# Four stacked graph layers on one core: SBUF tiles of gates and exponentials replaced by writes in place in PSUM, three GpSimd passes given to VectorE, new PSUM banks

**Trace summary.** The page is one execution under the profiler, slowest core; times in us unless marked ns, Lnnn a source line. Parts: engine busy times, 40 slices in busy tenths (PEclk is TensorE's granted clock), DMA queues, the critical chain, the costliest instruction groups (busy, mean ns, idle before and its releaser), DMA issues.

```text
span 1233.0 us, 23104 instructions
## 1 busy us (share of the span) xinstructions
PE 1074.1 (87%) x7424; PEld 967.1 (78%) x7424; DVE 1067.9 (87%) x3080; ACT 837.8 (68%) x2023; POOL 982.7 (80%) x1148
## 2 busy tenths in 40 slices
PE   1788999999999899998999899998999989999962
PEld 1678887888888788888878888888888887888952
DVE  4367999999899888988999888998899899898863
ACT  3355776767677766767767777777677767767653
POOL 5367888888888889888888988888888888888752
PEclk9999999999999999999999999999999999999976
DMA  6000011001111100111110111111011111000000
GB/s 175 26 18 1 27 35 36 25 11 36 35 36 35 36 15 21 35 36 36 35 35 2 35 35 35 35 35 32 5 35 35 35 36 35 26 9 26 10 9 17
DMA packets 69142, 38.10 MB, mean 31 GB/s; under 512 B 2336, under 2 KB 68384, under 8 KB 69024
## 3 DMA queue, kind: packets, MB, share of 16 engines
q1 hardware_dynamic: 69024, 36.59, 10.3%
HBM read 28.19 MB, written 8.39 MB: 30 GB/s over the span
## 4 chain that ended last, share of the span: by engine, by line
DVE 44%; PE 22%; POOL 17%; issue 11%; DMA 3%; ACT 2%; DVEq 0%; SPq 0%; POOLq 0%
DVE ST L819 8%; PE banks L1093 5%; PE banks L1094 4%; PE banks L1095 4%; DVE X L996 4%; POOL DN L392 3%; POOL RS L406 2%; DMA ADJT<-in_adjT 2%; DVE MV L825 2%; DVE HLR L956 2%; PE banks L1105 2%; DVE FH L1020 2%; DVE NM L823 2%; DVE EX L1026 2%; PE banks L1099 2%
## 5 line engine op out<-in xcount | busy, mean ns | idle before, releaser
L563 ACT ACTIVATE XH<-X,NR,RS 128x128 f32<-128x128 f32 x384 | 155.2, 482 | 85.6 <-POOL BI L424 50.7
L1093 PE MATMUL banks<-SH,WHI 128*128 128x256 f32 x576 | 173.7, 302 | 7.0 <-issue 5.5
L1094 PE MATMUL banks<-SL,WHI 128*128 128x256 f32 x576 | 165.8, 288 | 0.0
L1095 PE MATMUL banks<-SH,WLO 128*128 128x256 f32 x576 | 165.6, 287 | 0.0
L1093 PEld LDWEIGHTS banks<-SH,WHI 128*128 128x128 f32 x576 | 110.3, 191 | 14.8 <-issue 14.5
L819 DVE BATCH_NORM_STATS2 ST<-X 128x6 f32<-128x128 f32 x512 | 111.3, 279 | 3.3
L406 POOL TENSOR_TENSOR RS<-VE,MHALF 128x4 f32<-128x4 f32 x96 | 105.7, 1101 | 7.5
L1094 PEld LDWEIGHTS banks<-SL,WHI 128*128 128x128 f32 x576 | 110.2, 191 | 0.0
L1095 PEld LDWEIGHTS banks<-SH,WLO 128*128 128x128 f32 x576 | 110.0, 191 | 0.0
L1093 PE MATMUL banks<-H1H,WHI 128*128 128x512 f32 x128 | 55.0, 429 | 43.3 <-issue 28.3
L1099 PE MATMUL banks<-EYE,XH 128*128 128x128 f32 x384 | 56.2, 282 | 38.6 <-ACT XH L563 38.6
(11 more groups left out here) (190 smaller groups left out, 4261.1 us busy)
## 6 DMA issues: line engine op xcount, KB each, us to landing
X<-in_x SPq DMA_DIRECT2D x32, 256.0 KB, 4.1
ADJ<-in_adj SPq DMA_DIRECT2D x32, 256.0 KB, 4.4
ADJT<-in_adjT SPq DMA_DIRECT2D x32, 256.0 KB, 3.0
out<-OUT SPq DMA_DIRECT2D x32, 256.0 KB, 3.2
X<-in_split_w SPq DMA_DIRECT2D x2, 512.0 KB, 6.6
ROWV<-in_rows SPq DMA_DIRECT2D x1, 513.5 KB, 5.7
X3M<-in_split_w SPq DMA_DIRECT2D x1, 512.0 KB, 7.4
OUT<-in_split_w SPq DMA_DIRECT2D x1, 512.0 KB, 8.2
```

The costliest lines, as they stand in the source:

```text
L563: last = aa(dst[:, j], src[:, j], func, scale=scale[:, j:j + 1], bias=bias[:, j:j + 1])
L1093: mm(o, wh, hi, start=start, stop=False)
L1094: mm(o, wh, lo, start=False, stop=False)
L1095: return mm(o, wl, hi, start=False, stop=stop)
```

**Starting point.**

| | before |
|---|---|
| VectorE busy, whole span | 1067.9 us (87%) |
| TensorE busy, whole span | 1074.1 us (87%) |
| GpSimd busy, whole span | 982.7 us (80%) |
| ScalarE busy, whole span | 837.8 us (68%) |
| chain that ended last, by engine | VectorE 44%, TensorE 22%, GpSimd 17%, issue 11% |
| one step (start of `xc`, L917, 706.24 us, to the next, 741.80 us) | 35.56 us |
| VectorE passes of 128 x 512, mean: L970, L901, L1009 | 679, 674, 682 ns |
| VectorE passes, mean: L1015, L1020, L907 | 1104, 1064, 1046 ns |
| `xc`, two passes: L917, L918 | 474, 471 ns |
| GpSimd passes, mean: L462 `h1L`, L468 `at`, L473 `h2L`, L504 `x3m` | 1283, 1277, 1649, 1041 ns |

**Task.**

```python
h = relu(layernorm(x)); x = x + L0(h, adj)   # normalised graph convolution
h = relu(layernorm(x)); x = x + L1(h, adj)   # conv1 + conv2 (17 taps), messages exp(-dist)*adj, GRU
h = relu(layernorm(x)); x = x + L2(h, adj)   # attention split in left, self, right; layernorm
h = relu(layernorm(x)); x = x + L3(h, adj)   # gate*f_hom + (1-gate)*f_het, elu
# the ends of L1 and L3:
r, z = sigmoid(gi_r + gh_r), sigmoid(gi_z + gh_z)
nn = tanh(gi_n + r * gh_n); L1 = (1 - z) * nn + z * h
out = gate * f_hom + (1 - gate) * f_het; L3 = elu(out)
```

**Patch.** Results that ScalarE or VectorE wrote to SBUF tiles are written over their PSUM source: the tanh of the r gate and of nn, both exponentials, the mean half of conv2, the GRU difference, the gate of layer 3 and the exponential of elu (this one into bank 1, where r and the heterophily term have their place too). The copy of the heterophily term and ScalarE's scaled copy of `y0` go; VectorE reads PSUM. `h1L`, `h2L` and `at` move from GpSimd to VectorE, `x3m` goes (1 is taken off the layernorm's bias once, and `x3` clamps at -1). `xc` becomes one pass. `x1` becomes four passes of 128 x 128. Banks change, and with them the waits of TensorE.

```diff
 
 
-BANKS = {"conv2": 0, "u0": 7, "y0": 3, "cvM": 2, "h1T": 6, "conv1": 5, "msg": 6,
-         "sT": 3, "dist": 5, "nmp": 5, "gruT": 4, "h2T": 1, "sim": 2, "ctx": 6, "h3T": 5,
-         "g3": 5, "hg": 1, "fhom": 5, "hlA": 3, "hlB": 6, "r": 1, "z": 2, "hn": 3, "in": 4}
+BANKS = {"conv2": 0, "u0": 7, "y0": 7, "cvM": 3, "h1T": 6, "conv1": 5, "msg": 6,
+         "sT": 6, "dist": 5, "nmp": 5, "gruT": 4, "h2T": 6, "sim": 2, "ctx": 6, "h3T": 5,
+         "g3": 5, "hg": 1, "fhom": 5, "hlA": 3, "hlB": 6, "ex": 1, "r": 1, "z": 2, "hn": 3, "in": 4}
 
...
-                if b:
-                    at(b)
                 if d:
                     lnb(d)
                 if a:
                     xb(a)
-                if c:
-                    h2L(c)
                 if d:
                     rs3(d)
                 if a:
...
                     di(c)
                     dl(c)
-                if a:
-                    h1L(a)
                 if c:
                     hsd(c)
-                if d:
-                    x3m(d)
                 if a:
...
                 scaled(FH, bank("fhom"), DN[:, g.slot, 8:12]).then_inc(a_fh, 1)
 
-            def hete(g):
-                act.wait_ge(pe_hg, g.n + 1)
-                aa(HET[:], pair_wide("hg", D), ACT.Copy).then_inc(a_het, 1)
-
             def gate(g):
-                act.wait_ge(v_gp, g.n + 1)
-                aa(GP[:], GP[:], ACT.Tanh, scale=0.5).then_inc(a_gate, 1)
+                act.wait_ge(v_mix01, g.n * 2 + 1)
+                aa(gate_half(), gate_half(), ACT.Tanh, scale=0.5).then_inc(a_gate, 1)
 
             def ex(g):
                 act.wait_ge(v_mix, g.n + 1)
-                aa(EX[:], FH[:], ACT.Exp).then_inc(a_ex, 1)
+                aa(bank("ex"), FH[:], ACT.Exp).then_inc(a_ex, 1)
 
...
                 if e:
                     fh(e)
-                    hete(e)
                 if b:
...
                     h2Te(c)
                     h2H(c)
-                if a:
-                    yd(a)
                 if c:
...
                     low_parts()
                     tap_sums()
-                dve.wait_ge(a_yd, g.n + 1)
+                dve.wait_ge(pe_y0, g.n + 1)
+                dve.wait_ge(p_rs[0], g.n + 1)
                 dve.wait_ge(p_xb, g.n + 1)
-                vv.tensor_tensor(X1[:, s], X1[:, s], XB[:], ALU.add).then_inc(v_x1, 1)
+                for j in range(G):
+                    last = vv.scalar_tensor_tensor(X1[:, s, j], bank("y0")[:, j], DN[:, s, 4 + j:5 + j], XB[:, j],
+                                                   ALU.mult, ALU.add)
+                last.then_inc(v_x1, 1)
 
...
                 vv.tensor_tensor(SL[:, 0], parity(C1, 1), SH[:, 0].bitcast(F32), ALU.subtract)
                 vv.tensor_tensor(SL[:, 1:3], CD[:], SH[:, 1:3].bitcast(F32), ALU.subtract).then_inc(v_c1L, 1)
+
+            def h1L(g):
+                dve.wait_ge(a_h1T, g.n + 1)
+                dve.wait_ge(a_h1H, g.n + 1)
+                vv.tensor_tensor(H1L[:, g.slot], bank("h1T"), H1H[:, g.slot].bitcast(F32),
+                                 ALU.subtract).then_inc(v_h1L, 1)
+
+            def h2L(g):
+                dve.wait_ge(a_h2T, g.n + 1)
+                dve.wait_ge(a_h2H, g.n + 1)
+                vv.tensor_tensor(H2L[:], bank("h2T"), H2H[:].bitcast(F32), ALU.subtract).then_inc(v_h2L, 1)
+
+            def at(g):
+
+                dve.wait_ge(a_exp, g.n + 1)
+                vv.tensor_tensor(AT[:], bank("dist"), ADJT[:, g.slot], ALU.mult).then_inc(v_at, 1)
 
...
 
                 dve.wait_ge(a_m, g.n + 1)
-                vv.tensor_tensor(XCP[:].rearrange("p g (i t) -> p g i t", t=2),
-                                 H1T[:, g.slot].rearrange("p g (i t) -> p g i t", t=2),
-                                 MS.unsqueeze(3).to_broadcast([128, G, HALF, 2]), ALU.add).then_inc(v_xm, 1)
+                vv.tensor_tensor(XCP[:], halves_of(H1T[:, g.slot]),
+                                 mean_half().unsqueeze(1).to_broadcast([128, 2, G, HALF]), ALU.add).then_inc(v_xm, 1)
 
             def xc(g):
 
                 dve.wait_ge(pe_conv2, g.n + 1)
                 dve.wait_ge(v_xm, g.n + 1)
-                x = XCP[:].rearrange("p g (i t) -> p t g i", t=2)
-                parts = whole("conv2").rearrange("p (t g i) -> p t g i", t=2, g=G)
-                vv.scalar_tensor_tensor(x[:, 0], parts[:, 0], CW[:, 2:3], x[:, 0], ALU.mult, ALU.add)
-                vv.scalar_tensor_tensor(x[:, 1], parts[:, 1], CW[:, 2:3], x[:, 1], ALU.mult,
-                                        ALU.add).then_inc(v_xc, 1)
+                vv.scalar_tensor_tensor(whole("conv2"), whole("conv2"), CW[:, 2:3],
+                                        XCP[:].rearrange("p t g i -> p (t g i)"), ALU.mult, ALU.add).then_inc(v_xc, 1)
 
             def xcL(g):
                 dve.wait_ge(a_xcH, g.n + 1)
-                vv.scalar_tensor_tensor(XCL[:], XCP[:], 0.0, XCH[:].bitcast(F32), ALU.max,
+                vv.scalar_tensor_tensor(halves_of(XCL), conv2_halves(), 0.0, halves_of(XCH).bitcast(F32), ALU.max,
                                         ALU.subtract).then_inc(v_xcL, 1)
 
             def ni(g):
 
                 dve.wait_ge(a_q2, g.n + 1)
                 dve.wait_ge(a_r, g.n + 1)
-                vv.scalar_tensor_tensor(Q2[:], TR[:], 1.0, Q2[:], ALU.add, ALU.mult).then_inc(v_rq, 1)
+                vv.scalar_tensor_tensor(Q2[:], bank("r"), 1.0, Q2[:], ALU.add, ALU.mult).then_inc(v_rq, 1)
                 dve.wait_ge(v_rq, g.n + 1)
-                vv.tensor_tensor(Q2[:], bank("in"), Q2[:], ALU.add).then_inc(v_ni, 1)
+                vv.tensor_tensor(bank("in"), bank("in"), Q2[:], ALU.add).then_inc(v_ni, 1)
 
             def dh(g):
 
                 dve.wait_ge(a_nn, g.n + 1)
-                vv.tensor_tensor(DH[:], H1T[:, g.slot], Q2[:], ALU.subtract).then_inc(v_dh01, 1)
+                vv.tensor_tensor(bank("hn"), H1T[:, g.slot], bank("in"), ALU.subtract).then_inc(v_dh01, 1)
                 dve.wait_ge(a_z, g.n + 1)
                 dve.wait_ge(v_dh01, g.n * 2 + 1)
-                vv.scalar_tensor_tensor(DH[:], TZ[:], 1.0, DH[:], ALU.add, ALU.mult).then_inc(v_dh01, 1)
+                vv.scalar_tensor_tensor(DH[:], TZ[:], 1.0, bank("hn"), ALU.add, ALU.mult).then_inc(v_dh01, 1)
                 dve.wait_ge(v_dh01, g.n * 2 + 2)
-                vv.scalar_tensor_tensor(DH[:], DH[:], 0.5, Q2[:], ALU.mult, ALU.add).then_inc(v_dh, 1)
+                vv.scalar_tensor_tensor(DH[:], DH[:], 0.5, bank("in"), ALU.mult, ALU.add).then_inc(v_dh, 1)
 
...
             def de(g):
                 dve.wait_ge(a_sim, g.n + 1)
-                vv.tensor_tensor(DE[:], EE[:], ADJT[:, g.slot], ALU.mult).then_inc(v_de, 1)
+                vv.tensor_tensor(DE[:], bank("sim"), ADJT[:, g.slot], ALU.mult).then_inc(v_de, 1)
 
...
             def x3(g):
                 dve.wait_ge(p_lnb, g.n + 1)
-                vv.scalar_tensor_tensor(X3[:, g.slot % 2], CH[:], 0.0, X2[:, g.slot % 2], ALU.max,
+                vv.scalar_tensor_tensor(X3M[:, g.slot % 2], CH[:], -1.0, X2[:, g.slot % 2], ALU.max,
                                         ALU.add).then_inc(v_x3, 1)
 
             def bn3(g):
                 dve.wait_ge(v_x3, g.n + 1)
-                stats(3, g, X3[:, g.slot % 2]).then_inc(v_bn[3], 1)
+                stats(3, g, X3M[:, g.slot % 2]).then_inc(v_bn[3], 1)
 
             def h3L(g):
                 dve.wait_ge(a_h3H, g.n + 1)
                 vv.tensor_tensor(H3L[:], bank("h3T"), H3H[:].bitcast(F32), ALU.subtract).then_inc(v_h3L, 1)
 
             def gp(g):
-                dve.wait_ge(a_het, g.n + 1)
-                vv.tensor_tensor(GP[:], pair_wide("hg", 2 * D)[:, :, D:2 * D], row("L3_gnn_b_t"), ALU.add).then_inc(v_gp, 1)
+                dve.wait_ge(pe_hg, g.n + 1)
+                vv.tensor_tensor(gate_half(), gate_half(), row("L3_gnn_b_t"), ALU.add)
+                dve.wait_ge(a_fh, g.n + 1)
+                vv.tensor_tensor(FH[:], FH[:], het_half(), ALU.subtract).then_inc(v_mix01, 1)
 
             def mix(g):
 
-                dve.wait_ge(a_fh, g.n + 1)
-                dve.wait_ge(a_het, g.n + 1)
-                vv.tensor_tensor(FH[:], FH[:], HET[:], ALU.subtract).then_inc(v_mix01, 1)
                 dve.wait_ge(a_gate, g.n + 1)
-                dve.wait_ge(v_mix01, g.n * 2 + 1)
-                vv.scalar_tensor_tensor(FH[:], GP[:], 1.0, FH[:], ALU.add, ALU.mult).then_inc(v_mix01, 1)
+                vv.scalar_tensor_tensor(FH[:], gate_half(), 1.0, FH[:], ALU.add, ALU.mult).then_inc(v_mix01, 1)
                 dve.wait_ge(v_mix01, g.n * 2 + 2)
-                vv.scalar_tensor_tensor(FH[:], FH[:], 0.5, HET[:], ALU.mult, ALU.add).then_inc(v_mix, 1)
+                vv.scalar_tensor_tensor(FH[:], FH[:], 0.5, het_half(), ALU.mult, ALU.add).then_inc(v_mix, 1)
 
             def out_(g):
 
                 dve.wait_ge(a_ex, g.n + 1)
-                dve.wait_ge(p_x3m, g.n + 1)
```

(144 more changed lines are left out.)

**Effect.** Slower: a run takes 2.7% more time than it did.

The changed kernel took 1270.7 us (median of four executions, 1265.3 to 1278.11), the kernel before 1238.03 us beside it: ratio 1.0273, 95% interval 1.0226 to 1.0319. The change made the kernel slower, in the place and by nearly the amount forecast (1275). The profiled execution is the slowest of the four (1278.11 us); its span is 1276.2 us.

The account below looks back on a forecast made before the run. VectorE was taken as nearly always busy in the 35.56 us step. Bank 1's 3.6 us more, less 2.1 saved and 0.4 back, gave 1.1 us a step, 38 us over 34 steps: 1275 us, between 1225 and 1320.

Parts of the forecast that it names:

- Step 1: Bank 1, end of out_ to start of xc: gruH's new wait makes about 1.5 us some 5.1, 3.6 us more a step.
- Step 2: VectorE's passes: PSUM operands and xc save time, at, h2L and x1 add some; 2.1 us a step go, h1L aside.
- six passes: VectorE's two elu passes, z gate, L1015, L1020 and L907: 7.5 us become 4.1 with a PSUM operand.
- Step 3: x3's wait for GpSimd's layernorm passes, 1.75 us a step: shrinks little, 0.4 us back.
- The sum: Whole step: net 1.5 us slower, 0.4 us back, so 1.1 us a step; 38 us over 34 full steps.

**Why the prediction was right.**

**The cause.** The exponential of elu was put into bank 1 of PSUM, which gruH (the first matmuls of the GRU) writes first in the next step, so gruH waits for out_, the last reader of the exponential. Behind gruH stand the transposes on which h1L, VectorE's first pass, depends. With the exponential alone back in SBUF, and gruH no longer waiting for its last reader, the kernel took 1164.4 us; with it in bank 1 it took 1270.7 us. That one placement costs 106 us and turns a change that is worth 6% into a loss of 2.7%. The same wait added alone to the kernel before made 1366.9 us of 1239.2 (one execution).

**Step 1: a new serial piece between the last and the first pass of VectorE's step.** Forecast: some 5.1 us from the end of out_ to the start of xc, 4.4 us of it until h1L may start, where there had been 1.5 us. Right in kind and low in size. In the trace h1L started 6.15 us behind the end of out_ and xc 6.76 us (724.88 to 731.64). The 1.5 us was read from one step; the mean of the steady steps before the change is 0.74 us. The forecast took gruH's duration from the kernel before, where the granted clock is 1.0. After the new idle time of TensorE, 1.40 us, the granted clock is 0.5 (1.2 GHz) for most of gruH, whose matmuls then start 0.43 us apart and not 0.23. With TensorE kept busy by six useless matmuls in the gap, the clock stayed at 1.00, h1L started 4.44 us behind out_, the forecast's number, the step fell from 37.55 to 35.90 us and the kernel took 1234.8 us. The clock, which the prediction left out, is 36 of the 106 us. The Trainium skill, page "TensorE: Matmul & The Clock Gate", section "A second HAM failure mode: psum-queue depth-cycling", tells of a kernel that cycles through PSUM banks and idles briefly between groups of matmuls, by which the clock swings between its two levels. This trace agrees in the swing, with 1.0 and 0.5 in turn in each step, behind one idle time of 1.40 us.

**Step 2: what VectorE saves.** Forecast: six passes fall from 7.5 to 4.1 us a step, since they get a PSUM operand, and net of all additions, h1L too, 1.4 us go. The six passes did fall to 4.1 us (677 to 688 ns each), but the net saving was 3.0 us (33.5 to 30.5 us a step), so this term was too small by 1.6 us. What it left out is mostly passes that the change doesn't touch. With GpSimd's busy time down from 763 to 501 us in 900, one of the small SBUF passes behind deg's reduction (PW<-DEG) fell from 951 to 162 ns, and with the other small ones that is some 1.8 us a step by their durations. Against it stand 0.7 us lost in c1L's first pass (448 to 1190 ns) and x1, whose four passes cost some 0.4 us more than the one before and not 0.25. The rest, some 0.7 us, is small terms that no run separates.

The rule behind the forecast, that a pass with both inputs in SBUF is slow and one with a PSUM operand fast, is only half of it. In the kernel before, DE<-EE,ADJT had two SBUF inputs and took 679 ns. With the exponential back in SBUF, OUT went from 688 to 1600 ns, but EX<-EX,X3M took 681 ns, as little as from PSUM (688). What parts the two in the trace is which engine starts first: EX started together with GpSimd's DL pass, and DL took 1.83 us for 1.27; OUT started while DL ran, and ended 0.55 us behind it. In the kernel before, PW<-DEG took 1.01 us when it started behind GpSimd's HSD or X3M pass, with which it ended, and 156 ns in the step in which it started as that pass came to its end (564.19 us). So the elu pass on EX owed its 1.42 us to when it ran as much as to where its inputs were. The Trainium skill, page "SBUF — State Buffer", section "Who interferes with whom", has the rule that a VectorE instruction with two SBUF inputs contends with a GpSimd instruction that reads SBUF, and one with at most one such input doesn't, outside the modes that use both ports. The trace agrees: 1104 ns became 677 ns for FH - HET when HET moved to PSUM, and OUT took 688 ns from PSUM beside GpSimd passes that kept their 1.27 us, while x3, still with two SBUF inputs, took 1643 ns.

**Step 3: the wait of x3 for GpSimd's layernorm passes.** Forecast: 0.4 us back. This step failed: the wait went from 25.6 us in 520 to 0.8, 1.7 us a step. The prediction counted the one pass that left GpSimd's chain ahead of x3 (at, 1.28 us), and let VectorE arrive 1.9 us sooner. But GpSimd's other passes shortened too. From the start of VE, its first operation behind VectorE's bn2, to the end of the layernorm pass that x3 waits for, GpSimd took 5.16 us in one step before the change (724.85 to 730.01) and 2.81 after (710.88 to 713.69): 2.35 us less, where at is 1.28. Ahead of that stretch adji fell from 2198 to 1415 ns, and in the changed kernel GpSimd stands idle for 1.17 us there, waiting for bn2: its chain no longer came last. VectorE's new idle time at the start of the step is not the reason, since with the exponential back in SBUF, where h1L waits only 0.7 us a step, x3's wait is as small (1.2 us in 520).

**The sum.** Forecast 1.1 us a step, measured 1.4 (36.14 to 37.55 us): VectorE's idle time rose by 4.4 us, its work fell by 3.0 us. Costs that the forecast missed: the clock (1.7 us, left out), new waits for ScalarE ahead of xm and h2L (0.85 us), and a gap before xc that it read from one step with 0.93 us of wait, where the mean is 0.28 us (0.65 us). Gains that it missed: the saved work (1.6 us more than forecast) and x3's wait (1.3 us more). 3.2 us against 2.9 us: they nearly cancelled. The forecast also took 34 full steps. The loop has 36 steps, of which 28 work on all five groups, and gruH has an out_ to wait for in 29; 29 x 1.1 is 32 us and not 38, and 29 x 1.4 is 41 us, near the 43 us between the two profiled spans. The mechanism of the loss, a wait of gruH that the saved work doesn't pay for, and the direction came out as forecast. That the time came out within 5 us is luck: the terms were off by 3 us a step in both directions.

**What to carry to other kernels.**

When a result is written in place in PSUM, the bank lives on until its last reader; look up which matmul writes that bank next, and what stands behind that matmul in TensorE's queue. Here an SBUF tile of 128 x 512 is worth 106 us, and moving the two groups of transposes ahead of the waiting matmuls wins back 77 us without it (1270.7 to 1194.1 us, one execution). An idle stretch of TensorE is to be priced with the clock of the matmuls behind it, not with their duration in the kernel before.

**What the runs showed of the hardware.**

- An idle time of TensorE of 1.40 us (with another of 0.67 us that ended 2.4 us before its end), once in a step of 37.5 us, was followed by a granted clock of 0.5 in every steady step. With six more matmuls in it, which left 0.26 and 0.54 us of idle time, the clock stayed at 1.00, and the kernel was 36 us faster with more work.
- A VectorE pass on SBUF data lengthened when it started behind a running GpSimd pass, and kept its short time when it started first, at GpSimd's cost: EX<-EX,X3M took 1424 ns starting behind a GpSimd pass and 681 ns starting with the next one, which itself took 1.83 us for 1.27. Even a TENSOR_SCALAR on 128 x 4 took 951 ns before and 162 ns after, with no change to it.
